# Nine products a chunk at the start of an attention kernel, one move ahead of a load, and one unit's moves into cells of their own

## The chip, the cores and the metric

The kernel runs on the eight cores of one Trainium2 chip. Each core computes 16 of the 128 batches and exchanges nothing with the others. The metric is the device time of the slowest core, in microseconds (us).

## What is computed

Attention over 128 tokens and 16 heads of 32 with a mask, a residual and a layer norm, all in float32:

```python
q, k, v = heads(x @ Wq + bq), heads(x @ Wk + bk), heads(x @ Wv + bv)
scores = einsum('bhqd,bhkd->bhqk', q, k) / sqrt(32)
scores = where(mask[:, None] == 0, -inf, scores)
out = einsum('bhqk,bhkd->bhqd', softmax(scores), v)
x = layernorm(x + (out merged over heads) @ Wo + bo)      # eps 1e-5, no gain, no bias
```

Here x is 128 x 128 x 512 and the mask 128 x 128 x 128.

## The kernel before

**Engines.** TensorE (PE) multiplies into PSUM banks; its weight loads stand in the profile as PEld. VectorE (DVE), ScalarE (ACT) and GpSimd (POOL) work beside it. SyncE (SP) issues DMAs; its issues stand in the profile as SPq, those of ACT as ACTq. The program of each engine is written out by hand in the order in which that engine runs it. Between engines only semaphores order the work, and an engine that waits holds up everything behind it in its own program.

**Tiling.** A group is four batches, 512 tokens. A unit is one group and four heads (`HC`, 128 of the 512 features). So a core has 4 groups x 4 units = 16 units, u = 0 to 15 (`LAST`). For each unit PE makes K and Q of four heads (`k_of`, `q_of`), 32 small score products (`scores_of`) and later the products of probabilities and V (`attention_out`); between them stand blocks of twelve products for V of one batch or for the output projection of one batch (`fill`, in slot A or B, one PSUM bank each, `pT_bank` 0 and 1). For float32 accuracy at the fast product rate each operand is split into a high and a low part, and each product is done in three passes over four chunks of 128 of the contraction (high by high, high by low, low by high): twelve products of 128 x 512.

**The start.** `early` holds x of group 0 and, for the K and Q of units 0 and 1, the columns of Wk and Wq, in four chunks. ACT rounds a chunk to its high parts (`xT_high`, `four_high`), DVE subtracts for the low parts (`xT_low`, `four_low`), and PE may then take the chunk. `first_products(c)` are the six products of chunk c for K and Q of unit 0; `second_products` are the twelve each for K and Q of unit 1, which need nothing but the same four chunks. `keep_clock(n)` issues n dummy products on an identity; each stands as two rows of the profile. ACT evicts K and Q from PSUM with their biases (`k_out`, `q_out`). Unit 1's K lies in `pT_bank` 0 and its Q in `pT_bank` 1, the banks of V's blocks A and B, so PE's first V block waits for K's eviction and the second for Q's.

**A unit's softmax.** DVE adds the mask to the scores (`masked_scores`) and takes the maxima, four heads at a time (i = 0 to 3, one batch each); ACT takes the exponentials and their sums (`exps`, four of 128 x 128 for each i); DVE inverts the sums, POOL multiplies, DVE transposes blocks of 32 x 32 inside `turned_probs` (`turn`), and DMAs move those blocks into the cells in which the whole matrix is transposed (`move_blocks`): a half is two batches, and each half goes as four DMAs (a = 0 to 3) of 128 KB from `turned_probs` into `probsT`. PE's `attention_out(u)` waits for each half (`moved`). A half may be moved only after `attention_out(u - 1)` has read `probsT` (the count `o_done`). ACT and DVE then evict the output as high and low parts (`oT_high`, `oT_low`).

**SP's queue.** In each round u of its loop SP issues, in this order, some loads and stores, the first half of unit u - 1, the loads of the next x chunks that are due (`splits_x`; each waits until POOL has taken the low part of the chunk whose cells it overwrites), the second half of unit u - 1, and a store. ACT reads an x chunk for its high part at the end of a unit, POOL for the low part at the start of the next.

**The end.** The second half of unit 14 goes half from SP and half from ACT (`shared_move`, `move_part`): ACT waits for unit 14's last turn and for attention of unit 13, issues parts 2 and 3, and goes on to `rows_high(FINAL + 3)` and unit 15's exponentials. `attention_out(14)` waits until all of unit 15's scores have been masked (it writes into a bank of scores). For batches 2 and 3 of unit 15, PE transposes instead (`probs_transposed`), behind DVE's own multiplication (`normalise`, which waits for late exponentials). Wv's high and low parts (`vo_hi[0]`, in the profile `wv_hi`) are last read by V's sixteenth block (`v_done`), in unit 13.

Of the kernel before, what the change touches and what calls it, by code (L numbers as in the profile page):

```python
# [8 lines left out]
F32 = mybir.dt.float32  # L9
# [5 lines left out]
P = 128  # L15
# [10 lines left out]
def gnn_attention(nc, early, xT, x, adj, Wk, Wq, Wv, Wo, bkqv, bo, out):  # L26
# [33 lines left out]
    with ExitStack() as ctx:  # L60
# [229 lines left out]
        def splits_x(u):  # L290

            return [(g, c) for g in range(2, NG) for c in range(KC)
                    if u == (KC - 1 + min(c, 2) if g == 2 else KC * (g - 1) - 2 + c)]
# [5 lines left out]
        def t_count(i):  # L299
            return i - GB // 2 + 1  # L300

        def probsT_blocks():

            return probsT[:].rearrange("p h q -> p (h q)").rearrange(
                "p (n a i j c) -> p n a i j c", n=2, a=P // BLK, i=GB // 2, j=HC)

        def move_part(eng, half, a):
            eng.dma_start(probsT_blocks()[:, half, a, :, :, :].rearrange("p i j c -> p (i j c)"),  # L308
                          turned_probs[BLK * a:BLK * (a + 1), half, :, :, :, :].rearrange(
                              "p b i j c -> p (b i j c)")).then_inc(moved[half], 16)  # L310

        def shared_move(u, half):

            return (u, half) == (LAST - 1, 1)

        block = ctx.enter_context(nc.Block())

# [1 line left out]
        @block.sync  # L319
        def _(sp):  # L320
            def load_x(g, c):
                if g == 2 and c < 2:
                    sp.wait_ge(w_lo_ready[O], c + 2)
                elif g >= 2:
                    sp.wait_ge(xT_lo_ready, KC * (g - 2) + c - 1)
                sp.dma_start(x_staged(g, c), xT[g, c]).then_inc(x_loaded[g % 2][c], 16)

            def move_blocks(u, half):
                sp.wait_ge(turned, GB * u + 2 * half + 2)
                if u == 0:  # L330
                    sp.wait_ge(w_lo_ready[V], KC)
                else:
                    sp.wait_ge(o_done, u)
                for a in range(2 if shared_move(u, half) else P // BLK):
                    move_part(sp, half, a)

            def load_first(c):
                sp.dma_start(first_staged(c, 0), early[c, 0]).then_inc(x_loaded[0][c], 16)
                sp.dma_start(first_staged(c, 1), early[c, 1]).then_inc(four_loaded[c], 16)

            def load_weight(w, dram, i):
                sp.dma_start(w_staged(w, i), dram[i]).then_inc(w_loaded[w][i], 16)

            def load_adj(b):
                sp.wait_ge(mask_ready, b - GB + 1)
                sp.dma_start(adj_in[:, b % GB, :], adj[b // GB, :, b % GB, :]).then_inc(adj_loaded[b % GB], 16)

            def load_rows(b):
                if b < GB:
                    sp.wait_ge(xT_lo_first, KC + b + 1)  # L350
                elif b < GB + 2:
                    sp.wait_ge(*((w_lo_ready[Q], split_count(Q, 3)) if b == GB else (w_lo_ready[O], 1)))
                upto(sp, rows_stored[row_slot(b)], 16 * (row_uses(b) - 1))
                sp.dma_start(row_cells(b), x[b]).then_inc(rows_loaded[row_slot(b)], 16)

            def store(b):
                sp.wait_ge(*final_count(b))
                sp.dma_start(out[b], row_cells(b)).then_inc(rows_stored[row_slot(b)], 16)

            for c in range(KC):  # L360
                load_first(c)
            sp.dma_start(bias_cols[:], bkqv).then_inc(biases_loaded, 16)
            sp.dma_start(adj_in[:], adj[0]).then_inc(first_adj_loaded, 16)
            for i in range(KC):
                load_weight(V, Wv, i)
            load_weight(K, Wk, 2)
            load_weight(Q, Wq, 2)
            load_weight(K, Wk, 3)
            load_weight(Q, Wq, 3)
            for c in range(KC):  # L370
                load_x(1, c)
            for i in range(KC):
                load_weight(O, Wo, i)
            for b in range(GB, 2 * GB):
                load_adj(b)
            sp.dma_start(bo_all[:], bo.partition_broadcast(P)).then_inc(bo_loaded, 16)
            for u in range(1, NU):
                if u >= KC and u + 4 < NB:
                    load_adj(u + 4)
                if 2 < u < FINAL - 1:  # L380
                    load_rows(u + 1)
                if u < LAST - 1 and o_batch(u - 1, A) is not None:
                    store(o_batch(u - 1, A))
                move_blocks(u - 1, 0)
                for g, c in splits_x(u - 1):
                    if c < 2:
                        load_x(g, c + 2)
                    elif g + 1 < NG:
                        load_x(g + 1, c - 2)
                move_blocks(u - 1, 1)  # L390
                if u == 2:
                    for b in range(GB):
                        load_rows(b)
                    load_x(2, 0)
                    load_x(2, 1)
                if u < LAST - 1 and o_batch(u - 1, B) is not None:
                    store(o_batch(u - 1, B))
                if u == FINAL:
                    for b in range(FINAL, NB):
                        load_rows(b)  # L400
            store(FINAL - GB)
            move_blocks(LAST, 0)
            sp.wait_ge(moved[0], 64 * NU)
            for b in range(FINAL - GB + 1, FINAL):
                store(b)
            store(FINAL)
            store(FINAL + 1)
            store(FINAL + 3)
            for slot in reversed(range(ROW_SLOTS)):
                sp.wait_ge(rows_stored[slot], 16 * len(range(slot, NB, ROW_SLOTS)))  # L410
# [158 lines left out]
        def _(act):  # L569
# [95 lines left out]
            for i in range(KC):  # L665
                w_high(V, i)
            k_out(1)
            exps(0, 0)
            q_out(1)
            exps(0, 1)  # L670
            evict_v(0, A)
            exps(0, 2)
# [31 lines left out]
            rows_high(FINAL + 1)  # L704
            rows_high(FINAL + 2)
            oT_high(LAST - 2)
            act.wait_ge(turned, GB * LAST)
            act.wait_ge(o_done, LAST - 1)
            for a in (2, 3):
                move_part(nc.scalar, 1, a)  # L710
            rows_high(FINAL + 3)
            exps(LAST, 0)
            exps(LAST, 1)
# [258 lines left out]
        def _(pe):  # L972
# [17 lines left out]
            def high_high(m, w, c):  # L990
                nc.tensor.matmul(qk_bank(m, w)[:], kq_hi[:, w, m, block_cols(c)], xT_hi[0][:, c, :],  # L991
                                 start=(c == 0), stop=False)
# [20 lines left out]
                low_high(0, K, c)  # L1013
                low_high(0, Q, c)

            def second_products(w):
                for c in range(KC):
                    high_high(1, w, c)
                    high_low(1, w, c)
                    low_high(1, w, c)  # L1020

            def project(u, which, done):

# [60 lines left out]
            def attention_out(u, half=None):  # L1084
                g, c = divmod(u, KC)
                pe.wait_ge(v_ready, GB * (g + 1))
                if u == 0:
                    pe.wait_ge(q_ready, 1)
                else:
                    pe.wait_ge(o_lo_ready, u)  # L1090
                if u == LAST - 1:
                    pe.wait_ge(masked, GB * NU)
                if u == LAST:
                    pe.wait_ge(y_added, FINAL)
                for i in range(GB) if half is None else (2 * half, 2 * half + 1):
                    if by_blocks(u, i):
                        pe.wait_ge(moved[i // 2], 64 * (u + 1))
                    else:
                        pe.wait_ge(pT_ready, t_count(i))
                    for j in range(HC):  # L1100
                        h = HC * c + j
                        right = (probsT_blocks()[:, i // 2, :, i % 2, j, :] if by_blocks(u, i)
                                 else probsT[:, HC * i + j, :])
                        last = nc.tensor.matmul(ot_bank(u, half)[DH * j:DH * (j + 1), i * S:(i + 1) * S],  # L1104
                                                v[:, (GB * g + i) % V_SLOTS, DH * h:DH * (h + 1)],
                                                right,
                                                start=True, stop=True, tile_position=(0, DH * j))
                last.then_inc(o_done, 1)
# [38 lines left out]

            pe.wait_ge(ident_ready, 1)
            keep_clock(WARM_UP)
            first_products(0)  # L1150
            keep_clock(4)
            for c in range(1, KC):
                first_products(c)
            second_products(K)
            scores_of(0)
            second_products(Q)
            fill(0, A)
            fill(0, B)
            for u in range(1, LAST):
# [78 lines left out]
```

## Time and profile before

| what | us |
|---|---|
| median of 3 runs | 231.81 (231.56 to 232.52) |
| the profiled execution | 232.54 |
| its span on the slowest core (core 3) | 230.7 |
| spans of the eight cores | 229.6 to 230.7 |
| PE busy | 221.3 (96%) |
| DVE busy | 182.1 (79%) |
| ACT busy | 163.6 (71%) |
| POOL busy | 136.9 (59%) |

The page and, where no other core is named, the rows below are of core 3. Times in rows count from the core's first instruction. A row of the order of time gives the start, the length, the engine, the line, the operation, the tiles (out<-in) and the shapes; in brackets stand the idle time before it and what ended it. Ends of PE's products are modelled and overlap the next product; the distance from start to start is what a product takes. "x4" after a row means that four instructions in a row are merged.

### The profile page before, as it was taken

Reading aid. Unit: us, or ns where it says so; the run is one execution under the profiler, and the core shown is the slowest. Engines: PE = TensorE matmul, PEld = TensorE weight load, DVE = VectorE, ACT = ScalarE, POOL = GpSimd, SP = SyncE. Lnnn points to the kernel's source line nnn. Section 1 sums busy time; section 2 is a strip of 40 time slices with the busy share of each in tenths; the row PEclk is TensorE's granted clock in tenths of the full one; section 3 lists DMA queues with packets and bytes.
Section 4 is the critical chain, followed back from the end, with each engine's and each line's share of the span. In section 5 each row is a group of like instructions: output and inputs, shape, how many; then the busy total and the mean of one; then the engine's idle time right before and its main releaser. Section 6 shows DMA issues by size and latency. Waiting matters only on the chain.

```text
span 230.7 us, 5366 instructions; the slowest of 8 cores (229.6 to 230.7 us)
## 1 busy us (share of the span) xinstructions
PE 221.3 (96%) x1832; PEld 177.7 (77%) x1832; DVE 182.1 (79%) x350; ACT 163.6 (71%) x622; POOL 136.9 (59%) x159
## 2 busy tenths in 40 slices
PE   7699999999999999999999999999999999999991
PEld 7478787787787878788787888878787887877770
DVE  1449499887797969997795959999696858989964
ACT  4466989796979784929488593929568491968943
POOL 1038766658556759694727449583517457897541
PEclk9999999999999999999999999999999999999999
DMA  6799716098948575667682564346254943517334
GB/s 149 245 336 317 183 32 152 16 187 236 267 118 170 136 187 109 177 174 191 166 173 99 128 121 92 91 149 140 63 126 134 226 96 62 124 34 198 91 136 182
DMA packets 29258, 34.69 MB, mean 150 GB/s; under 512 B 3376, under 2 KB 20784, under 8 KB 29232
## 3 DMA queue, kind: packets, MB, share of 16 engines
q1 hardware_dynamic: 28800, 33.84, 57.2%
q10 hardware_dynamic: 432, 0.52, 0.9%
q8 instruction: 14, 0.23, 0.5%
q14 instruction: 12, 0.10, 0.3%
HBM read 13.90 MB, written 4.19 MB: 78 GB/s over the span
## 4 chain that ended last, share of the span: by engine, by line
PE 77%; DVE 6%; DMA 5%; SPq 3%; ACT 3%; issue 3%; POOL 1%; ACTq 1%; DVEq 0%
PE pT_bank L980 32%; PE kq_bank L980 27%; PE scores L1073 7%; PE oy_bank L1104 6%; DMA probs<-early 3%; SPq L308 2%; DMA probsT<-turned_probs 2%; DVE probs L764 1%; ACT probs L622 1%; POOL probs L448 1%; PE pT_bank L991 1%; DVE moments L820 1%; PE pT_bank L995 1%; PE pT_bank L999 1%; DVE rows L814 1%
## 5 line engine op out<-in xcount | busy, mean ns | idle before, releaser
L622 ACT ACTIVATE probs<-probs,neg_max 128x128 f32<-128x128 f32 x256 | 99.1, 392 | 8.8 <-DVE neg_max L772 8.8
L448 POOL TENSOR_TENSOR probs<-probs,inv_sum 128x512 f32<-128x512 f32 x62 | 64.8, 1047 | 66.7 <-DVE inv_sum L784 66.6
L622 ACT ACTIVATION_READ_ACCUMULATOR probs<-probs,neg_max 128x1 f32 x256 | 49.1, 192 | 0.0
L791 DVE STREAM_TRANSPOSE turned_probs<-probs 128x512 f32<-128x512 f32 x62 | 42.9, 693 | 6.2 <-DMA probsT<-turned_probs 3.2
L764 DVE TENSOR_TENSOR probs<-scores,mask_add 128x512 f32<-128x512 f32 x64 | 42.9, 672 | 3.7 <-PE scores L1073 3.7
L772 DVE TENSOR_REDUCE neg_max<-probs 128x4 f32<-128x512 f32 x64 | 43.9, 685 | 2.1
L980 PE MATMUL kq_bank<-xT_hi,kq_hi 128*128 128x512 f32 x100 | 40.3, 403 | 0.0
L980 PE MATMUL kq_bank<-xT_lo,kq_hi 128*128 128x512 f32 x100 | 39.2, 392 | 0.0
L980 PE MATMUL kq_bank<-xT_hi,kq_lo 128*128 128x512 f32 x100 | 38.9, 389 | 0.0
L589 ACT ACTIVATE k_all<-kq_bank,bias_cols 128x512 f32<-128x512 f32 (+1 forms) x15 | 10.1, 672 | 33.2 <-PE kq_bank L980 31.6
L980 PE MATMUL pT_bank<-wv_hi,xT_hi 128*128 128x512 f32 x64 | 25.4, 397 | 0.0
L980 PE MATMUL pT_bank<-wv_lo,xT_hi 128*128 128x512 f32 x64 | 25.0, 391 | 0.0
L980 PE MATMUL pT_bank<-wv_hi,xT_lo 128*128 128x512 f32 x64 | 24.9, 389 | 0.0
L980 PEld LDWEIGHTS kq_bank<-xT_hi,kq_hi 128*128 128x128 f32 x100 | 18.8, 188 | 5.1
L980 PEld LDWEIGHTS kq_bank<-xT_hi,kq_lo 128*128 128x128 f32 x100 | 18.8, 188 | 4.2
L980 PEld LDWEIGHTS kq_bank<-xT_lo,kq_hi 128*128 128x128 f32 x100 | 18.8, 188 | 3.6
L434 POOL TENSOR_SCALAR mask_add<-adj_in 128x128 f32<-128x128 int32 x16 | 12.7, 799 | 13.4 <-DMA adj_in<-adj 13.4
L980 PE MATMUL pT_bank<-wo_hi,oT_hi 128*128 128x512 f32 x52 | 20.5, 393 | 0.0
L980 PE MATMUL pT_bank<-wo_lo,oT_hi 128*128 128x512 f32 x52 | 20.2, 389 | 0.0
L980 PE MATMUL pT_bank<-wo_hi,oT_lo 128*128 128x512 f32 x52 | 20.2, 389 | 0.0
L1073 PEld LDWEIGHTS scores<-k_all,q_all 32*128 32x128 f32 x512 | 15.7, 186 | 4.1 <-issue 4.1
L1073 PE MATMUL scores<-k_all,q_all 32*128 32x128 f32 x512 | 18.8, 283 | 0.0
(134 smaller groups left out, 373.3 us busy)
## 6 DMA issues: line engine op xcount, KB each, us to landing
probsT<-turned_probs SPq DMA_DIRECT2D x122, 128.0 KB, 2.7
rows<-x SPq DMA_DIRECT2D x16, 256.0 KB, 4.6
result<-rows SPq DMA_DIRECT2D x15, 256.0 KB, 2.4
probs<-early SPq DMA_DIRECT2D x8, 256.0 KB, 6.6
x_raw<-xT SPq DMA_DIRECT2D x8, 256.0 KB, 4.0
probsT<-Wv SPq DMA_DIRECT2D x4, 256.0 KB, 10.1
rows<-xT SPq DMA_DIRECT2D x4, 256.0 KB, 11.4
adj_in<-adj SPq DMA_DIRECT2D x12, 64.0 KB, 4.2
```

The costliest lines, as they stand in the source:

```text
L308: eng.dma_start(probsT_blocks()[:, half, a, :, :, :].rearrange("p i j c -> p (i j c)"), turned_probs[BLK * a:BLK * (a + 1), half, :, :, :, ...
L434: nc.gpsimd.tensor_scalar(mask_add[:, g % 2, i, :].rearrange("p (b r) -> p b r", r=BLK), adj_in[:, i, :].rearrange("p (r b) -> p b r", r=B ...
L448: nc.gpsimd.tensor_tensor(probs[two][:, heads(i), :], probs[two][:, heads(i), :], inv_sum[:, two, heads(i)].unsqueeze(2).broadcast_to([P, ...
L589: last = nc.scalar.activation(k_all[:, u % 2, :cut].rearrange("p (i b r) -> p i b r", b=P // BLK, r=BLK), qk_bank(u, K)[:, :cut].rearrange ...
L622: last = nc.scalar.activation(probs[two][:, h, :], probs[two][:, h, :], ACT.Exp, bias=neg_max[:, two, h:h + 1], accum_out=exp_sum[:, two, ...
L764: nc.vector.tensor_tensor(probs[u % 2][:, heads(i), :], scores[:, :, i * S:(i + 1) * S], mask_add[:, g % 2, i, :].unsqueeze(1).broadcast_t ...
L772: nc.vector.tensor_reduce(neg_max[:, two, heads(i)], probs[two][:, heads(i), :], axis=AX_X, op=ALU.max, negate=True).then_inc(max_ready, 1)
L791: nc.vector.transpose(turned_probs[:, half, :, i % 2, :, :].rearrange("p b j c -> p j b c"), probs[u % 2][:, heads(i), :].rearrange("p j ( ...
L814: nc.vector.tensor_tensor(row_cells(b), o_bank(b, slot), row_cells(b), ALU.add).then_inc(y_added, 1)
L980: last = nc.tensor.matmul(dst, left[a](c), right[b](c), start=(c == 0 and a == b), stop=(c == KC - 1 and a == 1))
L1073: last = nc.tensor.matmul(scores[:, j, cols], q_all[head, u % 2, cols], k_all[head, u % 2, cols], start=True, stop=True, tile_position=(DH ...
L1104: last = nc.tensor.matmul(ot_bank(u, half)[DH * j:DH * (j + 1), i * S:(i + 1) * S], v[:, (GB * g + i) % V_SLOTS, DH * h:DH * (h + 1)], rig ...
```

## The change

There are three edits.

1. **Start.** PE runs, for each chunk c, the six products of unit 0 and at once the three of unit 1's K; then all twelve of unit 1's Q; then scores of unit 0. The four dummies after chunk 0 are gone. On ACT, the eviction of unit 1's Q moves ahead of the first four exponentials of unit 0.
2. **Unit 4.** In SP's round u = 5 the second half of unit 4 is issued ahead of the x load.
3. **Unit 14.** Both halves of unit 14 go into `vo_hi[0]`, seen as float32, instead of `probsT`, and `attention_out(14)` reads them there. They wait for `v_done` of all 16 batches instead of `o_done`; unit 15's half waits for `o_done` of 14, not 15. All four parts of the second half go from SP; ACT's wait and its two issues are gone.

```diff
-        def probsT_blocks():
-
-            return probsT[:].rearrange("p h q -> p (h q)").rearrange(
-                "p (n a i j c) -> p n a i j c", n=2, a=P // BLK, i=GB // 2, j=HC)
...
-        def shared_move(u, half):
-
-            return (u, half) == (LAST - 1, 1)
+        def probsT_blocks(u):
+
+            cells = (vo_hi[0][:].bitcast(F32).rearrange("p k n -> p (k n)") if u == LAST - 1
+                     else probsT[:].rearrange("p h q -> p (h q)"))
+            return cells.rearrange("p (n a i j c) -> p n a i j c", n=2, a=P // BLK, i=GB // 2, j=HC)
...
                 if u == 0:
                     sp.wait_ge(w_lo_ready[V], KC)
+                elif u == LAST - 1:
+                    sp.wait_ge(v_done, NB)
                 else:
-                    sp.wait_ge(o_done, u)
-                for a in range(2 if shared_move(u, half) else P // BLK):
-                    move_part(sp, half, a)
+                    sp.wait_ge(o_done, min(u, LAST - 1))
+                for a in range(P // BLK):
+                    sp.dma_start(probsT_blocks(u)[:, half, a, :, :, :].rearrange("p i j c -> p (i j c)"),
...
                 move_blocks(u - 1, 0)
+                if u == KC + 1:
+                    move_blocks(u - 1, 1)
                 for g, c in splits_x(u - 1):
...
-                move_blocks(u - 1, 1)
+                if u != KC + 1:
+                    move_blocks(u - 1, 1)
...
             k_out(1)
+            q_out(1)
             exps(0, 0)
-            q_out(1)
             exps(0, 1)
...
             oT_high(LAST - 2)
-            act.wait_ge(turned, GB * LAST)
-            act.wait_ge(o_done, LAST - 1)
-            for a in (2, 3):
-                move_part(nc.scalar, 1, a)
             rows_high(FINAL + 3)
...
-            first_products(0)
-            keep_clock(4)
-            for c in range(1, KC):
+            for c in range(KC):
                 first_products(c)
-            second_products(K)
+                second_products(K, c)
+            for c in range(KC):
+                second_products(Q, c)
             scores_of(0)
-            second_products(Q)
             fill(0, A)
```

On PE, from the end of chunk 0 to the first product of chunk 1, before (the banks `kq_bank` and `oy_bank` are unit 0's K and Q, `pT_bank` is unit 1's):

```order
L999 MATMUL kq_bank<-xT_hi,kq_lo 128x512
L999 MATMUL oy_bank<-xT_hi,kq_lo 128x512
L1140 MATMUL scores<-ident 128x128 x4
L991 MATMUL kq_bank<-xT_hi,kq_hi 128x512
L991 MATMUL oy_bank<-xT_hi,kq_hi 128x512
```

The same place in the changed kernel:

```order
L994 MATMUL kq_bank<-xT_hi,kq_lo 128x512
L994 MATMUL oy_bank<-xT_hi,kq_lo 128x512
L986 MATMUL pT_bank<-xT_hi,kq_hi 128x512
L990 MATMUL pT_bank<-xT_lo,kq_hi 128x512
L994 MATMUL pT_bank<-xT_hi,kq_lo 128x512
L986 MATMUL kq_bank<-xT_hi,kq_hi 128x512
L986 MATMUL oy_bank<-xT_hi,kq_hi 128x512
```

Three products of unit 1's K have taken the place of the dummies, and the same three follow each later chunk.

On SP, the moves of unit 4 in round 5, before, with the semaphores that a row waits for:

```order
L308 DMA probsT<-turned_probs 128x1x256 [waits o_done,turned]
L308 DMA probsT<-turned_probs 128x1x256 x3
L326 DMA x_raw<-xT 128x512 [waits xT_lo_ready]
L308 DMA probsT<-turned_probs 128x1x256 [waits o_done,turned]
L308 DMA probsT<-turned_probs 128x1x256 x3
```

And in the changed kernel:

```order
L329 DMA probsT<-turned_probs 128x1x256 [waits o_done,turned]
L329 DMA probsT<-turned_probs 128x1x256 x3
L329 DMA probsT<-turned_probs 128x1x256 [waits o_done,turned]
L329 DMA probsT<-turned_probs 128x1x256 x3
L318 DMA x_raw<-xT 128x512 [waits xT_lo_ready]
```

The x load has gone behind the second half.

On ACT, from the output eviction of unit 13 to unit 15's first exponentials, before:

```order
L637 ACTIVATE oT_hi<-oy_bank,bias_cols 128x512 [waits y_done,o_done]
L308 DMA probsT<-turned_probs 128x1x256 [waits o_done,turned]
L308 DMA probsT<-turned_probs 128x1x256
L643 ACTIVATE xT_hi<-rows 128x512 [waits q_done,late_bo_added]
L622 ACTIVATE probs,exp_sum<-probs,neg_max 128x128 [waits max_ready]
```

And on SP in the changed kernel, unit 14's two halves:

```order
L329 DMA wv_hi<-turned_probs 128x1x256 [waits v_done,turned]
L329 DMA wv_hi<-turned_probs 128x1x256 x3
L329 DMA wv_hi<-turned_probs 128x1x256 [waits v_done,turned]
L329 DMA wv_hi<-turned_probs 128x1x256 x3
L354 DMA result<-rows 128x512 [waits normed]
```

The two DMAs have left ACT's program and stand as parts of the second half on SP, with other cells and another wait.

## Rows read from the trace of the kernel before

**Rows 1.** Spans of the cores, us, and mean granted clock.
```profile
core 2: 230.7 us, clock 1.000
```

**Rows 2.** The page's first part: busy us (share of the span) xinstructions.
```profile
PE 221.3 (96%) x1832; PEld 177.7 (77%) x1832; DVE 182.1 (79%) x350; ACT 163.6 (71%) x622; POOL 136.9 (59%) x159
```

**Rows 3.** PE of core 3 in order of time, start: start, us, what.
```profile
6.58 1.05 PE L1140 MATMUL scores<-ident 128*128 128x128 f32 x8
...
8.52 0.47 PE L991 MATMUL kq_bank<-xT_hi,kq_hi 128*128 128x512 f32 x1 [0.89 <-ACT kq_hi L576]
...
11.48 0.48 PE L991 MATMUL kq_bank<-xT_hi,kq_hi 128*128 128x512 f32 x1 [1.32 <-ACT kq_hi L576]
...
13.04 0.47 PE L991 MATMUL kq_bank<-xT_hi,kq_hi 128*128 128x512 f32 x1
...
14.49 0.40 PE L991 MATMUL pT_bank<-xT_hi,kq_hi 128*128 128x512 f32 x1
...
17.33 1.17 PE L1073 MATMUL scores<-k_all,q_all 32*128 32x128 f32 x32
...
21.28 0.39 PE L980 MATMUL pT_bank<-wv_hi,xT_hi 128*128 128x512 f32 x1
```

**Rows 4.** Order of time, PE of core 3, around unit 4's attention.
```profile
85.11 0.64 PE L1104 MATMUL oy_bank<-probsT,v 128*32 128x128 f32 x16 [0.39 <-DMA probsT<-turned_probs]
```

**Rows 5.** Order of time, PE of core 3, end.
```profile
211.47 0.39 PE L980 MATMUL pT_bank<-wo_hi,oT_lo 128*128 128x512 f32 x1
...
212.01 1.14 PE L1104 MATMUL scores<-probsT,v 128*32 128x128 f32 x32
...
215.75 0.39 PE L980 MATMUL scores<-wo_hi,oT_lo 128*128 128x512 f32 x1
...
216.26 0.66 PE L1080 MATMUL oy_bank<-ident,probs 128*128 128x128 f32 x4
```

**Rows 6.** Order of time, PE of core 2, chunks 2 and 3.
```profile
11.80 0.47 PE L991 MATMUL kq_bank<-xT_hi,kq_hi 128*128 128x512 f32 x1 [1.66 <-ACT kq_hi L576]
...
13.25 0.40 PE L991 MATMUL kq_bank<-xT_hi,kq_hi 128*128 128x512 f32 x1
```

**Rows 7.** Order of time, DVE of core 3, Wv's low parts.
```profile
16.35 2.50 DVE L740 TENSOR_TENSOR wv_lo<-probsT,wv_hi 128x512 fp32r<-128x512 f32 x4 [2.44 <-ACT wv_hi L572]
```

**Rows 8.** Order of time, ACT of core 3, units 0 and 1.
```profile
20.20 0.40 ACT L622 ACTIVATE probs<-probs,neg_max 128x128 f32<-128x128 f32 x1 [1.75 <-DVE neg_max L772]
...
21.76 0.67 ACT L602 ACTIVATE q_all<-pT_bank,scaled_bias 128x512 f32<-128x512 f32 x1
...
27.78 0.58 ACT L612 ACTIVATE v<-pT_bank 128x512 f32<-128x512 f32 x1
```

**Rows 9.** Order of time, SP of core 3, units 4 and 5.
```profile
75.83 3.33 SPq L308 DMA_DIRECT2D probsT<-turned_probs  x4
79.20 0.59 SPq L326 DMA_DIRECT2D x_raw<-xT  x1
79.89 2.44 SPq L308 DMA_DIRECT2D probsT<-turned_probs  x4
```

**Rows 10.** Chain that ended last, core 3: start, us, what.
```profile
81.74 3.33 DMA probsT<-turned_probs
```

**Rows 11.** Waits of PE of core 2: us in total, times, longest us.
```profile
PE oy_bank L1104 <- DMA probsT<-turned_probs: 0.3, 1, 0.3
```

**Rows 12.** Order of time, POOL of core 3, unit 6.
```profile
89.26 2.55 POOL L426 TENSOR_TENSOR xT_lo<-x_raw,xT_hi 128x512 fp32r<-128x512 f32 x2
```

**Rows 13.** Order of time, ACT of core 3, unit 14.
```profile
206.73 1.32 ACTq L308 DMA_DIRECT2D probsT<-turned_probs  x2
```

**Rows 14.** Order of time, DVE of core 3, unit 15.
```profile
207.31 0.69 DVE L772 TENSOR_REDUCE neg_max<-probs 128x4 f32<-128x512 f32 x1
...
210.36 0.18 DVE L784 RECIPROCAL inv_sum<-exp_sum 128x4 f32<-128x4 f32 x1 [0.52 <-ACT probs L622]
210.47 1.29 DVE L764 TENSOR_TENSOR probs<-scores,mask_add 128x512 f32<-128x512 f32 x2
```

More of the change, by code:

```diff
@@ L300, in t_count @@
             return i - GB // 2 + 1
-        def probsT_blocks():
-            return probsT[:].rearrange("p h q -> p (h q)").rearrange(
-                "p (n a i j c) -> p n a i j c", n=2, a=P // BLK, i=GB // 2, j=HC)
[L307 to L310, printed above, removed]
-        def shared_move(u, half):
-            return (u, half) == (LAST - 1, 1)
+        def probsT_blocks(u):
+            cells = (vo_hi[0][:].bitcast(F32).rearrange("p k n -> p (k n)") if u == LAST - 1
+                     else probsT[:].rearrange("p h q -> p (h q)"))
+            return cells.rearrange("p (n a i j c) -> p n a i j c", n=2, a=P // BLK, i=GB // 2, j=HC)
         block = ctx.enter_context(nc.Block())
@@ L331, in move_blocks @@
                     sp.wait_ge(w_lo_ready[V], KC)
-                else:
-                    sp.wait_ge(o_done, u)
-                for a in range(2 if shared_move(u, half) else P // BLK):
-                    move_part(sp, half, a)
+                elif u == LAST - 1:
+                    sp.wait_ge(v_done, NB)
+                else:
+                    sp.wait_ge(o_done, min(u, LAST - 1))
+                for a in range(P // BLK):
+                    sp.dma_start(probsT_blocks(u)[:, half, a, :, :, :].rearrange("p i j c -> p (i j c)"),
+                                 turned_probs[BLK * a:BLK * (a + 1), half, :, :, :, :].rearrange(
+                                     "p b i j c -> p (b i j c)")).then_inc(moved[half], 16)
             def load_first(c):
@@ L1014, in first_products, with second_products @@
                 low_high(0, Q, c)
[L1016 to L1020, printed above, removed]
+            def second_products(w, c):
+                high_high(1, w, c)
+                high_low(1, w, c)
+                low_high(1, w, c)
             def project(u, which, done):
@@ L1101, in attention_out @@
                         h = HC * c + j
-                        right = (probsT_blocks()[:, i // 2, :, i % 2, j, :] if by_blocks(u, i)
+                        right = (probsT_blocks(u)[:, i // 2, :, i % 2, j, :] if by_blocks(u, i)
                                  else probsT[:, HC * i + j, :])
```

## The prediction, made before the changed kernel had run

> **What bounds the kernel now.** I read the spans of all cores first, then the page's busy table, then the order of time on TensorE (PE), and only then the engines that PE waits for. The slowest cores need 230.7 us; core 2 is one of them, at a mean granted clock of 1.000 [rows 1]. PE is busy 221.3 us of that [rows 2], and from the fourth chunk of the input on it runs nearly without a hole. So a microsecond is worth something only where PE stands idle, and there are four such places. Two are at the start: core 3's PE waits 0.89 us for chunk 1 and 1.32 us for chunk 2 [rows 3]. One is in the middle: 0.39 us for unit 4's turned probabilities [rows 4]. One is at the end: two starts, at 212.01 and 216.26, come 0.54 and 0.51 us after the row before them [rows 5], where 0.30 would do (below). Everything else is off the path: whatever shifts PE at the start shifts the whole kernel, as long as the other engines come along.
>
> **Part 1, the start.** Six products of a chunk take 14.49 - 13.04 = 1.45 us, twelve of unit 1 take 17.33 - 14.49 = 2.84 [rows 3]; so a product is 0.23 and a change to another kind 0.07. Before, PE ran six products a chunk (unit 0's K and Q), four dummies of 1.05 us in all after chunk 0 [rows 3], and with the last chunk done unit 1's twelve K products, scores of unit 0 and twelve Q products. Now unit 1's three K products of a chunk (0.69) stand behind its six, the dummies go, and scores stand behind Q. On core 3, chunk 0 ends at 6.58, its K products at 7.27. Chunk 1 comes at 8.52 as before and is done at 10.66; chunk 2 comes at 11.48 and is done at 13.62; chunk 3, which started at 13.04, waits until 13.62 and is 0.58 late. Only three K products are behind chunk 3, not twelve: 9 x 0.23 = 2.07 less 0.58 leaves **1.5 us gained**. Scores come at 13.62 + 1.45 + 0.69 + 2.76 + 0.07 = 18.6, unit 0's first V product, at 21.28 before [rows 3], at 19.8. On core 2, chunk 2 comes at 11.80 and chunk 3 ran at 13.25 [rows 6]; now 11.80 + 2.14 = 13.94, 0.69 late: **1.4 us gained**. Bounds: 2.07 where chunk 3 comes later than PE is done, 0.69 where only chunk 0's K products find a hole. Both cores' own rows lie in the upper half, so I take 1.4 to 1.5. The dummies cost nothing before and nothing now: they stood in the hole.
>
> What is late next? Scores of unit 0 end at 18.6 + 1.17 instead of 18.5. DVE could mask them before only behind Wv's four low parts, which ended at 16.35 + 2.50 = 18.85 [rows 7]; so the masking, and ACT's first exponential behind it, at 20.20 after 1.75 us of idle time [rows 8], come about 1.0 us later. Were unit 1's Q still evicted behind these four exponentials (20.20 to 21.76), PE would have to wait for that bank at its second V block, 2.8 us after 19.8. Moved ahead, the eviction (0.67 us [rows 8]) lies in the 1.75 us of idle time and costs nothing; if that cover went, it would push the exponentials back by its length. The K eviction ahead of it ended at 20.20 - 1.75 = 18.45; 0.6 late with chunk 3 it is done at 19.05, and PE asks for its bank at 19.8. ACT's second V eviction ran from 27.78 to 28.36 [rows 8]; it comes 1.0 later for the exponentials and 0.6 earlier because the Q eviction has left that stretch, so it is done at 28.8. PE asks for it 24 V products, scores and 12 K products (5.5 + 1.2 + 2.8) after 19.8, at 29.3. So the covers are 0.7 and 0.5 us, and nothing is charged.
>
> **Part 2, unit 4's second move.** SP issues four moves of the first half at 75.83, the x load at 79.20, four moves of the second half at 79.89 [rows 9]. The last of them goes out at 81.74 and lands 3.33 us later [rows 10]; PE has waited 0.39 us [rows 4], core 2's 0.3 [rows 11]. Moved ahead of the load, the four go out 0.69 us earlier and land at 84.4, while PE asks at 85.11 - 0.39 = 84.7. So the stall goes whole, with 0.3 to spare: **0.39 (core 3), 0.3 (core 2)**. The bounds are that and nothing, if the landing and not the place in the queue is what is slow; I take the first, since the issue times carry it. The x load goes out 2.45 us later, at 81.65, and lands near 85 (3.33 later; it is twice as large as a move, so perhaps 86). Its readers are ACT and then POOL, and POOL takes up its two chunks only from 89.26 [rows 12]: 3 us of cover. On ACT, unit 4's output eviction queues behind it and may come 1 us late; DVE's low part and masking of unit 6 queue behind that, and PE needs these only at its next scores, a whole unit later. No charge; without that cover it would cost up to 1 us.
>
> **Part 3, unit 14's moves.** They go to Wv's high parts, which no product reads any more, so the first half need not wait for attention of unit 13, and all four parts of the second half go from SP. What counts is ACT: it waited for unit 14's last turn, issued two moves from 206.73 on for 1.32 us [rows 13], and only then came to unit 15's exponentials. DVE stood 0.52 us for those at 210.36; the last masking of unit 15 behind that (210.47 plus 1.29 = 211.76 [rows 14]) let PE's attention of unit 14 go at 212.01. Without the two issues the exponentials are held by unit 15's first maxima alone, which are done at 207.31 + 0.69 = 208.0 [rows 14], and four of them (1.56) are done at 209.6; the 0.52 goes, and masking is done at 211.24. PE's product before starts at 211.47 [rows 5], so PE goes at 211.77: **0.24 gained**. The transposes at 216.26 hang on the same chain (DVE's late multiplication, 0.5 earlier too); the product before them starts at 215.75 [rows 5], so they could go at 216.05: 0.21 more, **0.45 in all**. Against it: SP now issues four parts from 206.7, at 2.44 / 4 = 0.61 us each [rows 9]; the last goes at 208.55 and lands, by the 3.33 us of [rows 10], at 211.9. PE reads that half 0.57 us after 211.77. Cover: 0.4 us. At the pace of the moves of 75.83 (3.33 / 4 = 0.83 [rows 9]) the last lands at 212.5 and 0.2 of the 0.45 is lost. Bounds 0.2 and 0.45; I take 0.45, since with the first half gone early SP has nothing else to issue there.
>
> **Sum.** Core 3: 1.5 + 0.39 + 0.45 = 2.3. Core 2: 1.4 + 0.3 + 0.45 = 2.1. The slowest core sets the time, and core 2 becomes it: **-2.1 us**. The profiled execution took 232.54 us, 1.84 more than its span; the median of the runs is 231.81. What lies outside the span doesn't change, so I take the 2.1 off the median: **229.7 us**, 0.9% faster. Beyond about 0.5% (1.2 us) a measurement of this kernel can tell a difference from none.
>
> **Rivals.**
> *A. The other engines don't come along* (12%). ACT's queue gains only about 1.0 us by unit 1 (the second V eviction even loses 0.4) where PE gains 1.4 to 1.5. If one of the covers is thinner than worked out, PE waits there and gives back about 0.5: 230.2. Against it: each cover exceeds what is asked.
> *B. The moves come no earlier where it counts* (12%). Unit 4's or unit 14's second half lands as late as before; then unit 14's new place only changes where the data lie. Left are 1.4 of the start and some 0.2 of the end: 230.2. For it: the margins are 0.3 and 0.4 us on landings of 3.33. Against it: both are issued earlier or as early as before.
> *C. The chunks bunch* (9%). If chunks 1 to 3 come close together on the slowest core, the nine products push chunk 3 back: 0.7 at the start and half of the rest, 0.4, give 230.7, within 0.5%.
> *D. PE's clock drops* (5%), slower. Without the four dummies PE is idle from 7.27 to 8.52, 1.25 us instead of 0.89. If it fell from 2.4 to 1.2 GHz there, a product would cost 0.46 instead of 0.23. The wait for chunk 2 (11.48 - 10.66 = 0.8) hides three or four slow ones; with the 18 of chunks 1 and 2 slow, chunk 3 starts at 8.52 + 18 x 0.46 = 16.8 instead of 13.6, 3.2 lost against 2.1 gained: 232.9. It decides from about 13 slow products on. Against it: chunk 2 followed 1.32 us of idle time, and chunk 3 behind it still ran its six in 1.45 us [rows 3].
> The Trainium skill, TensorE: Matmul & The Clock Gate, Part 1, says that the slow clock is the default and that steady activity releases it. By that rule taking out work that only kept PE busy speaks against this change, and the time would be D's; the rows show a hole of D's length without a loss, so it has D's chance and no more.
>
> **How the numbers follow.** Forecast 62%, A 12, B 12, C 9, D 5. Faster than 230.65: the forecast and most of A and B: 0.79. Within 0.5%: C and the rest of A and B: 0.16. Slower: D: 0.05. The range's lower end takes a start of 2.07 with both other gains whole, 231.81 - 2.9 = 228.9; the upper end takes in A, B and C: 230.8.
>
> **What would show it.** In the changed profile: nine products a chunk on PE, V's first product on core 3 near 19.8, and no PE wait from there to 84; none on moved probabilities near 83; the x load's chunk evicted late on ACT with no PE wait behind; unit 15's exponentials right behind DVE's first maxima; attention of unit 14 right behind the product before it. Wrong would be: PE waiting on an ACT eviction between 18 and 30, products 0.46 apart after chunk 0, or attention of unit 14 split by a wait for its second half.

## The result, and the profile after

The changed kernel took **251.31 us** (median; 250.77 to 251.44) where the kernel before took 231.78 beside it: a ratio of **1.083, interval 1.080 to 1.087**, 8% slower where 0.9% faster was forecast. The first view to read is again the spans of the cores, of the changed kernel:

```profile
core 3: 228.0 us, clock 0.995
...
core 5: 227.1 us, clock 0.998
core 6: 248.7 us, clock 0.874
core 7: 248.6 us, clock 0.873
```

Six cores need 227 to 228 us, where the slowest needed 230.7 before [rows 1]; cores 6 and 7 need 21 more. They differ in the last column, the mean granted clock. The page of core 7 has it over time, in 40 slices, after its busy row, which answers to [rows 2]:

```profile
PE 241.8 (97%) x1824; PEld 195.8 (79%) x1824; DVE 183.2 (74%) x350; ACT 165.0 (66%) x622; POOL 136.4 (55%) x159
...
PEclk9988888888888888888888888888999999999997
```

PE is busy 20.5 us longer with eight rows fewer (the four dummies stood as two rows each). The stretches of core 7 (us, PE busy and count, granted clock, DMA share, GB/s):

```profile
0.00:13.00 13.00, 11.47 (x47) 1.00 0.82 225
13.00:100.00 87.00, 87.00 (x653) 0.81 0.63 155
100.00:172.00 72.00, 72.00 (x544) 0.81 0.49 122
172.00:174.00 2.00, 2.00 (x10) 0.85 0.72 161
174.00:250.00 76.00, 69.33 (x577) 0.97 0.47 121
```

and the same of core 3 in the same execution:

```profile
13.00:100.00 87.00, 87.00 (x758) 1.00 0.65 175
```

From 13 us on core 7 is granted 0.81 of the clock, for 160 us, and then all of it again. PE is busy throughout, as on core 3, and does 653 instructions where core 3 does 758. In order of time on PE, core 7, the fall itself (start, us, what):

```profile
12.37 0.39 PE L994 MATMUL pT_bank<-xT_hi,kq_lo 128*128 128x512 f32 x1
12.60 0.39 PE L986 MATMUL kq_bank<-xT_hi,kq_hi 128*128 128x512 f32 x1
12.83 0.41 PE L986 MATMUL oy_bank<-xT_hi,kq_hi 128*128 128x512 f32 x1
13.07 0.43 PE L990 MATMUL kq_bank<-xT_lo,kq_hi 128*128 128x512 f32 x1
13.33 0.43 PE L990 MATMUL oy_bank<-xT_lo,kq_hi 128*128 128x512 f32 x1
13.59 0.43 PE L994 MATMUL kq_bank<-xT_hi,kq_lo 128*128 128x512 f32 x1
```

A product comes every 0.23 us ahead of 13.07 and every 0.263 behind it, in the middle of chunk 3. Of 160 us at that rate 160 x (1 - 0.227 / 0.263) = 21.9 are lost; the spans of cores 7 and 5 differ by 21.5. So **the whole loss is the clock of two cores**; PE of core 7 waited for no engine and no DMA but, as before, 1.5 us for the identity at the very start.

In each of those six executions at least one neighbouring pair of cores (0 and 1, 2 and 3, 4 and 5, 6 and 7) was in this state: one pair in three of them, two in one, all four in two. Both cores of a pair always go together. I call that a **fall** (a pair with a mean clock of 0.871 to 0.881; it costs 20 to 22 us, and one pair is enough). Rarer is another disturbance, of a whole die and at other clocks (254 to 264 us, 8 executions of 246, two of the ten of the moves alone and one of the 99 of the kernel before among them); it is counted neither as a fall nor in the times without one.

### The profile page after: what moved, and what is told of

Read it like the earlier page. It is cut to its first block, busy times and chain, and to the rows that moved or that the text cites. A ratio compares the mean times of both kernels' runs of the same rounds, so it can differ in the third digit from the quotient of the medians.

```text
span 248.6 us, 5349 instructions; the slowest of 8 cores (226.9 to 248.7 us)
## 1 busy us (share of the span) xinstructions
PE 241.8 (97%) x1824; PEld 195.8 (79%) x1824; DVE 183.2 (74%) x350; ACT 165.0 (66%) x622; POOL 136.4 (55%) x159
## 4 chain that ended last, share of the span: by engine, by line
PE 96%; DVE 2%; ACT 1%; issue 0%; POOL 0%; POOLq 0%; ACTq 0%
PE pT_bank L975 39%; PE kq_bank L975 33%; PE scores L1067 8%; PE oy_bank L1098 6%; PE scores L975 2%; PE scores L1134 2%; PE pT_bank L986 1%; PE pT_bank L994 1%; PE pT_bank L990 1%; PE scores L1098 1%; DVE moments L818 1%; PE kq_bank L986 1%; PE kq_bank L990 0%; PE oy_bank L986 0%; PE oy_bank L990 0%; PE oy_bank L994 0%
## 5 line engine op out<-in xcount | busy, mean ns | idle before, releaser
L975 PE MATMUL kq_bank<-xT_hi,kq_hi 128*128 128x512 f32 x100 | 43.4, 434 | 0.0
L975 PE MATMUL kq_bank<-xT_lo,kq_hi 128*128 128x512 f32 x100 | 42.1, 421 | 0.0
L975 PE MATMUL kq_bank<-xT_hi,kq_lo 128*128 128x512 f32 x100 | 42.0, 420 | 0.0
L975 PE MATMUL pT_bank<-wv_hi,xT_hi 128*128 128x512 f32 x64 | 27.6, 431 | 0.0
L975 PE MATMUL pT_bank<-wv_hi,xT_lo 128*128 128x512 f32 x64 | 27.0, 422 | 0.0
L975 PEld LDWEIGHTS kq_bank<-xT_hi,kq_lo 128*128 128x128 f32 x100 | 20.9, 209 | 4.4
L975 PEld LDWEIGHTS kq_bank<-xT_lo,kq_hi 128*128 128x128 f32 x100 | 21.0, 210 | 3.9
L1067 PEld LDWEIGHTS scores<-k_all,q_all 32*128 32x128 f32 x512 | 17.9, 209 | 4.6 <-issue 4.2
L975 PE MATMUL pT_bank<-wo_lo,oT_hi 128*128 128x512 f32 x52 | 21.5, 413 | 0.0
L975 PE MATMUL pT_bank<-wo_hi,oT_lo 128*128 128x512 f32 x52 | 21.5, 413 | 0.0
L1067 PE MATMUL scores<-k_all,q_all 32*128 32x128 f32 x512 | 21.2, 308 | 0.0
L779 DVE RECIPROCAL inv_sum<-exp_sum 128x4 f32<-128x4 f32 x64 | 10.8, 169 | 13.7 <-ACT probs L621 13.2
```

What stands on the lines that cost most here:

```text
L779: nc.vector.reciprocal(inv_sum[:, two, heads(i)], exp_sum[:, two, heads(i)]).then_inc(inv_ready, 1)
L975: last = nc.tensor.matmul(dst, left[a](c), right[b](c), start=(c == 0 and a == b), stop=(c == KC - 1 and a == 1))
L1067: last = nc.tensor.matmul(scores[:, j, cols], q_all[head, u % 2, cols], k_all[head, u % 2, cols], start=True, stop=True, tile_position=(DH ...
```

## The experiments

Counts of falls are counts of executions. Times "without a fall" are medians of the others. A letter in an expectation (P, H, M, O, Q, C) stands for the theory in brackets behind it; C there is not the prediction's C.

**The moves alone** (the start as before, parts 2 and 3 as changed):

```diff
-            for c in range(KC):
+            first_products(0)
+            keep_clock(4)
+            for c in range(1, KC):
                 first_products(c)
-                second_products(K, c)
             for c in range(KC):
-                second_products(Q, c)
+                second_products(K, c)
             scores_of(0)
+            for c in range(KC):
+                second_products(Q, c)
```

> The changed kernel with the start of the kernel before: six products a chunk, four dummies, scores ahead of Q, and Q's eviction behind the first exponentials; unit 4's move and unit 14's cells stay changed. Theory 1 (the start without holes makes the limiter cut PE's clock to 0.81 on pairs of cores): granted clock about 1.00 on all cores all through, spans 229.9 to 230.2, time 231.0 (before less 0.3 to 0.4 at unit 4 and 0.45 at the end). Theory 2 (the clock falls on this chip now whatever the kernel, or because of the moves): a pair of cores at about 0.875 mean clock, 250.

Measured: 231.36 us against 231.88, ratio 0.998 (0.997 to 0.999); no fall in 10, all on one chip.

**The start alone** (the kernel before with the changed loop on PE, and q_out(1) ahead of exps(0, 0) on ACT), three times, on three chips:

> The kernel before with the new start alone: nine products a chunk, no dummies, scores behind Q, Q's eviction ahead of the exponentials. Theory 1: a pair of cores or more falls to 0.81 near 13 us for about 159 us, time 251; undisturbed cores have spans of 228.2 to 229. If the moves were the cause: clock 1.00 everywhere, 230.2 to 230.5.

> The kernel before with the new start alone, again: 2 of 20 pairs fell. Theory H: falls as often as in the changed kernel (4 pairs of 10), most executions near 252, the others at 230.7. Rival C (it needs the start and the moves): hardly any, median 230.7.

> The new start alone, on two other chips 6 of 68 pair executions. Theory H (the weight of the unbroken products up to 13 us, where it does the same as the changed kernel): as often as the changed kernel beside it, most executions near 252. Rival C (the start together with the moves): 1 pair in 10, median 230.7.

Measured: 230.97, 230.76 and 230.72 us, 230.59 without a fall, ratio 0.995 (0.993 to 0.996 in the first); falls in 2 of 5, 4 of 12 and 1 of 6.

**K early in chunk 0 alone** (no dummies, unit 1's K products of chunks 1 to 3 behind chunk 3):

```diff
-            for c in range(KC):
+            first_products(0)
+            second_products(K, 0)
+            for c in range(1, KC):
                 first_products(c)
+            for c in range(1, KC):
                 second_products(K, c)
```

> The changed kernel, but only chunk 0 has its three K products of unit 1 behind it; the other nine come after chunk 3, so PE's holes ahead of chunks 1 and 2 stay (about 1.2 and 1.3 us). No dummies, scores behind Q. Theory 1 in its form 'the holes between the chunks keep the clock': clock 1.00, gain 0.7 at the start and 0.75 later, time 230.3. Theory 3 (what trips it is the long run without scores between, or the missing dummies): clock falls, 250 or more.

Measured: 230.74 us, ratio 0.995 (0.993 to 0.996), no fall in 4.

**Scores ahead of Q** (nine a chunk, but scores_of(0) ahead of unit 1's Q, and q_out(1) behind exps(0, 0) on ACT), three times:

> The changed kernel with scores of unit 0 ahead of Q again (and Q's eviction behind the first exponentials, as before); nine products a chunk stay. Theory 1: the fall stands near 13 us, ahead of the scores in either place, so it stays: 251. Theory 3 (the long run of products up to the scores): clock 1.00, about 229.8 to 230.5, as PE may wait up to 1 us for ACT's evictions.

> The changed kernel with scores of unit 0 ahead of unit 1's Q and its Q evicted behind the exponentials, again: no pair fell in 16 pair executions, though PE does the same as in the changed kernel up to 15 us. Theory H: the falls come near 13 us, so the order behind cannot matter: about as often as in the changed kernel, most executions near 251, the others at 230.7. Rival Q (what follows in the stretch of 15 to 20 us decides, as PE waits 0.6 us for the evicted Q there): no fall again, 230.6 to 231.0.

> The changed kernel with scores ahead of Q, on two other chips 3 of 64 pair executions. It has the moves of the changed kernel, and does the same on PE up to 15 us. Theory H: as often as the changed kernel beside it. Rival C (start with moves): also as often. Rival Q (the stretch of 15 to 20 us, where PE pauses 0.6 us here, counts too): 1 pair in 20, median 231.0.

Measured: 230.68, 231.03 and 230.95 us, 230.83 without a fall; falls in 0 of 4, 2 of 12 and 2 of 12. PE waits 0.6 us for unit 0's evicted Q here (only three products stand between that Q and the scores), and it is 0.6 slower than the changed kernel without a fall.

**The changed kernel itself**, twice more, on chips 8 and 2:

> The changed kernel itself, once more. In its six executions 13 of 24 neighbouring pairs of cores (0 and 1, 2 and 3, ...) fell to a granted clock of 0.81 near 13 us and took 249 us; of the start-only kernel, with the same work on PE up to 18 us, 2 of 20 pairs fell, of the kernel with scores ahead of Q none of 16. Theory P (a pair falls when neither of its two cores has paused since the input's first chunk; in the profile 6 and 7 had no pause and fell, 0 to 3 paused 0.5 to 0.9 us and did not): some executions again near 251 and some near 230.0, by how early chunk 1 happens to land on each pair; in the profile every fallen pair has no pause, every pair with a pause stays at 0.99. Rival M (a matter of that chip or that moment): no execution falls, all at 230.0. Rival C (the start together with the moves): 251 in every execution.

> The changed kernel, beside the next three on one chip. So far 22 of its 56 pair executions fell to a mean clock near 0.875, on two chips. If that is the kernel's own: again 3 to 5 pairs in 10, nearly every execution near 251. If it is the chip's: as often as the start alone beside it.

Measured: first 251.02 us (229.93 to 251.44), falls in 7 of 8; then 230.29 (229.62 to 251.41), falls in 3 of 7, ratio without them **0.993 (0.991 to 0.995)**. In the first trace cores 4 and 5 fell, though core 4 had paused 0.5 us ahead of chunk 1; a pause on one core doesn't save the pair. Nor does the lack of one fell it: in the first trace of the changed kernel cores 4 and 5 had no pause either and kept a mean clock of 0.998, which spoke against theory P from the start. All five executions without a fall, 229.62 to 230.29, are faster than every execution of the kernel before (231.22 at least).

**The pause filled with light work**, in the changed kernel (above) and in the kernel before (below):

```diff
                 second_products(K, c)
+                if c == 0:
+                    keep_clock(8)
```

```diff
-            keep_clock(4)
+            keep_clock(11)
             for c in range(1, KC):
                 first_products(c)
+                if c == 1:
+                    keep_clock(4)
```

> The changed kernel with eight dummy products (2.1 us) on PE behind chunk 0's nine, where it waited up to 2.0 us for chunk 1. No core can pause between chunk 0 and Q. Theory P: all four pairs fall in nearly every execution, 250 to 252 us, granted clock 0.81 from about 13 us on. Rival M: as the changed kernel beside it. Rival D (the clock suffers from a pause, as my prediction had it): no fall, 230.0 to 230.5, since the pause is filled.

> The kernel before with dummies in its two pauses at the start: eleven instead of four behind chunk 0 and four behind chunk 1 (2.9 and 1.05 us). No product, move or eviction stands elsewhere. Theory P: pairs fall here too, 251 to 254 us, at 0.81 from about 13 us on. If it needs the real products of unit 1 and not merely a busy PE: no fall, 231.9 to 232.5. Rival M: as the kernel before, 232.

Measured: 230.94 us with falls in 2 of 10; 233.51 with none in 10, ratio 1.007 (1.005 to 1.009). Theory P is out: in the traced execution one core paused 0.3 us and the others not at all, and pairs fell less often than in the changed kernel on the same chip (7 of 8).

**The pause filled with real products** (in place of the dummies, nine behind chunk 0's nine; in the kernel before thirteen and four):

```diff
+            def heavy(count):
+                for _ in range(count):
+                    nc.tensor.matmul(scores[:, 0, :], kq_hi[:, K, 0, block_cols(0)], xT_hi[0][:, 0, :], start=True, stop=True)
```

> As the kernel with eight dummies behind chunk 0's nine products, but what fills the pause are nine real products of chunk 0 (2.07 us at 0.23), written where the scores come later and never read. The dummies are identity by identity in 0.26 us each; with them pairs fell in 2 of 40 pair executions, in the changed kernel, with pauses, in 22 of 56. Theory H (what lets a pair fall is the weight of the products up to 13 us, unbroken by a pause or by lighter work): 250 to 252 us in every execution, most pairs down, 0.81 from near 12 us. Rival O (weight has nothing to do with it, the order or the timing of the products does): as with the dummies, 230.6 to 231.0 us and falls in about one execution of five.

> The kernel before with real products of chunk 0 in its two pauses, thirteen (3.0 us) behind chunk 0 and four (0.92) behind chunk 1, in place of the dummies, which left all 40 pairs at full clock at 233.5. Theory H: pairs fall, 252 to 254 us. Rival O: 233 to 234 with no fall, since products, moves and evictions stand in the order of before.

Measured: 251.86 us with falls in 3 of 4; 244.43 with falls in 2 of 4, where the kernel before beside them had 1 in 23 and the start alone 4 in 12. This speaks for H, weakly: it is eight executions on one chip, and the light filling ran on another.

**The pause kept** (chunk 0's K products behind chunk 1's six), four times, on two chips:

```diff
-            for c in range(KC):
+            first_products(0)
+            for c in range(1, KC):
                 first_products(c)
+                if c == 1:
+                    second_products(K, 0)
                 second_products(K, c)
```

> The changed kernel with unit 1's three K products of chunk 0 taken behind chunk 1's six, so that PE pauses 1.8 to 2.9 us after chunk 0 on every core, as it does not in the changed kernel. The rest is the changed kernel. Theory P: no pair falls, 229.9 to 230.7 us (chunk 2 is 0.7 later behind the three, chunk 3 does not notice much). Rival C: 251. Rival M: as the changed kernel beside it. Rival D: the long pause lowers the clock, over 232.

> The changed kernel with chunk 0's K products behind chunk 1's six, so that PE pauses after chunk 0: no pair at 0.875 in 48 pair executions, two executions with a whole die down, as the kernel before has them too. Theory H: again none, 230.3 to 230.9 in nearly all. If the pause does not matter: as often as the changed kernel beside it.

> The version with the pause kept, loaded twice on one chip (this and the next). On one chip none of its 12 executions fell to 0.875 on a pair, on another all 8 did. If the chip decides: this and the next fall alike. If it is the load of the program: one may fall in nearly all of its executions and the other in none. If it is chance in each execution: both in about 8 of 20.

> The same kernel, loaded once more on the same chip. As in the run before if the chip decides, free of it if the load does.

Measured: 230.66 us, no fall in 12; on the other chip 251.9, 251.95 and 251.85, falls in 8 of 8, 6 of 7 and 5 of 6. Three loads of the program on that chip behaved alike, so the load doesn't decide, and a pause is no protection. In the first trace on that other chip, core 4, stretches as above, of PE alone:

```profile
8.00:9.00 1.00, 0.37 (x2) 1.00 0.50 135
...
13.00:14.00 1.00, 1.00 (x6) 0.85 1.09 391
14.00:15.00 1.00, 1.00 (x6) 0.81 0.90 336
```

PE stood most of the ninth microsecond and fell within the fourteenth all the same.

Put together, executions with a fall of all, by chip (in the first comparison the chip isn't recorded):

| kernel | first | chip 1 | chip 2 | chip 6 | chip 8 |
|---|---|---|---|---|---|
| before | 0 of 6 | 0 of 14 | 6 of 27 | 1 of 23 | 0 of 29 |
| moves alone | | 0 of 10 | | | |
| changed | 6 of 6 | | 3 of 7 | | 7 of 8 |
| start alone | | 2 of 5 | 1 of 6 | 4 of 12 | |
| scores ahead | | 0 of 4 | 2 of 12 | 2 of 12 | |
| K early in chunk 0 | | 0 of 4 | | | |
| pause kept | | | 19 of 21 | | 0 of 12 |
| light fill, changed / before | | | | | 2 of 10 / 0 of 10 |
| real fill, changed / before | | | | 3 of 4 / 2 of 4 | |

**Shown**: the loss is the fall, and the changed kernel falls more often than the kernel before beside it, in 6 of 6 against 0 of 6 and in 7 of 8 against 0 of 29. On chip 2 the two can't be told apart (3 of 7 against 5 of 17 beside it). In all it is 16 of 21 against 7 of 99. Filling a pause doesn't prevent falls, and leaving one doesn't.

**Likely**: that the start brings them and not the moves. The start alone fell in 2 of 5 against 0 of 14 and in 4 of 12 against 1 of 23, though on chip 2 in 1 of 6 against 5 of 17; the moves alone in none of 10, on a chip where the changed kernel itself never ran.

**Argued, not shown**: that more real products ahead of 13 us make falls more frequent. For it stand the eight executions with the real fill; against it, scores ahead of Q, which does the same on PE until 15 us, when a fall has come, and fell in only 4 of 28. The one chip that it shares with the changed kernel gives 2 of 12 against 3 of 7, too few to tell, so the difference may be the chips'.

**Open**: what in an order of products makes a pair fall. The chip seems to have a say, and not by being good or bad: the pause kept fell on chip 2 and not on chip 8, the changed kernel less on 2 than on 8. All runs on chip 8 were made together, so chip and moment aren't separated there.

## Why the prediction was wrong, point by point

**The step that failed is the clock, in "The sum" and in rival D.** Every term of the sum was read off one execution at full clock [rows 1], and I took that clock for a property of the kernel. It is one of the execution: the kernel before ran 91 of 99 executions at it (six of them known by their time alone), the changed kernel 5 of 21. The only clock loss that I weighed was the fall to 1.2 GHz after a pause (D), and what I held against it, a pause of 1.32 us without a loss [rows 3], is true and doesn't bear on this: the granted clock fell under load, to 0.81 and not to 0.50, and stayed there for 160 us. The term stood at 0, with D beside it at 5% and 1.1 us above the kernel before; on core 7 of the first trace it measured +21.5 us, and a fall came in 16 of 21 executions.

The Trainium skill, TensorE: Matmul & The Clock Gate, Part 1, also says that a limiter takes a whole die to 13/16 of the clock once three of its cores run dense matmuls, and holds it while the load lasts. The traces agree on the level (0.81). They differ in that pairs of cores fall as a rule and a whole die rarely (8 executions of 246), that the full clock is back at 172 to 174 us under the same load, and that the kernel before keeps eight busy cores at full clock in most executions. By that rule both kernels would run at 0.81, so it doesn't tell them apart; that the fall seen here is this limiter is not shown.

A clock that falls under load, in either kernel, should have been a rival with a price of its own.

**Without a fall the mechanisms came, and two terms were off.** The trace of the changed kernel's last run has none. Its slowest core is core 1:

```profile
core 1: 228.3 us, clock 0.998
```

Order of time, PE of core 1, against [rows 3] and [rows 5]:

```profile
9.61 0.47 PE L986 MATMUL kq_bank<-xT_hi,kq_hi 128*128 128x512 f32 x1 [1.98 <-ACT kq_hi L575]
...
11.76 0.39 PE L986 MATMUL kq_bank<-xT_hi,kq_hi 128*128 128x512 f32 x1
...
13.81 0.39 PE L986 MATMUL kq_bank<-xT_hi,kq_hi 128*128 128x512 f32 x1
...
18.66 1.17 PE L1067 MATMUL scores<-k_all,q_all 32*128 32x128 f32 x32
19.76 0.50 PE L975 MATMUL pT_bank<-wv_hi,xT_hi 128*128 128x512 f32 x1
...
82.69 1.08 PE L1098 MATMUL oy_bank<-probsT,v 128*32 128x128 f32 x32
...
209.53 0.39 PE L975 MATMUL pT_bank<-wo_hi,oT_lo 128*128 128x512 f32 x1
209.85 1.08 PE L1098 MATMUL scores<-wv_hi,v 128*32 128x128 f32 x32
...
213.49 0.39 PE L975 MATMUL scores<-wo_hi,oT_lo 128*128 128x512 f32 x1
213.71 0.62 PE L1074 MATMUL oy_bank<-ident,probs 128*128 128x128 f32 x4
```

and all its waits:

```profile
PE kq_bank L986 <- ACT kq_hi L575: 2.0, 1, 2.0
PE scores L1134 <- POOL ident L492: 1.5, 1, 1.5
```

- *Part 1.* Nine products take 2.05 to 2.15 us, and chunks 2 and 3 follow without a wait. V's first product comes at 19.76 (forecast 19.8, before 21.28), but from other arrivals: chunk 1 came at 9.61, 1.1 later than on core 3 before, and nothing is waited for behind it. That is rival C, on this core: in the old order V would come at 9.61 + 30 x 0.227 + (21.28 - 17.33) = 20.4 (an estimate), so the new one gains 0.6 here (C's price was 0.7). That V came near the forecast is thus partly luck. On core 3, in the first trace, it was 19.66, again with chunk 1 late, at 9.50. Over all eight cores V's first product came at 20.45 to 21.40 before and at 18.58 to 19.76 in this trace. Over the executions without a fall the start alone gave 231.87 - 230.59 = 1.3 in time, forecast 1.4 to 1.5; chunk 0's three products alone, beside the moves, 231.31 - 230.74 = 0.6 (the lower bound was 0.69).
- *The covers*, rows of ACT, core 1:

```profile
19.01 0.69 ACT L601 ACTIVATE q_all<-pT_bank,scaled_bias 128x512 f32<-128x512 f32 x1
21.40 0.40 ACT L621 ACTIVATE probs<-probs,neg_max 128x128 f32<-128x128 f32 x1 [1.70 <-DVE neg_max L767]
...
28.06 0.59 ACT L611 ACTIVATE v<-pT_bank 128x512 f32<-128x512 f32 x1
...
206.09 0.40 ACT L621 ACTIVATE probs<-probs,neg_max 128x128 f32<-128x128 f32 x1 [1.70 <-DVE neg_max L767]
```

  Unit 1's Q is evicted ahead of the exponentials, which still wait 1.70 us; the second V eviction ends at 28.65, PE asks for its bank at 29.38. No wait: rival A didn't come.
- *Part 2.* Unit 4's attention is one row of 32, with no wait where 0.39 stood [rows 4]. Rival B didn't come.
- *Part 3.* Attention of unit 14 starts 0.32 behind the product before it, not 0.54 [rows 5], the transposes 0.22, not 0.51: 0.22 + 0.29 = 0.51, forecast 0.45. Unit 15's exponentials are held by DVE's maxima alone (the row of 206.09), as forecast.
- *What lies outside the span.* I let it stand at 1.84. It is 1.79 us in the median of the kernel before and 1.78 in the start alone, but **2.02** in the changed kernel and 2.04 in the moves alone. The other kernels with the moves have 2.0 to 2.1, those without 1.8. So it belongs to the moves, and costs 0.23; why wasn't tried. The median span of the slowest core without a fall fell by 1.9 (230.1 to 228.2, forecast 2.1) and the time by 1.65 (231.87 to 230.22, forecast 2.1).
- *Rival D*'s fall occurs, but in another kernel, and with 8 slow products instead of the 18 that were priced. With the pause kept, stretches of core 4 in its first trace, PE alone:

```profile
9.00:10.00 1.00, 0.57 (x2) 0.87 1.00 333
10.00:11.00 1.00, 1.00 (x4) 0.50 1.08 340
...
12.00:13.00 1.00, 1.00 (x4) 0.50 0.84 301
13.00:14.00 1.00, 1.00 (x5) 0.92 1.01 352
```

  PE had stood still from 7.3 to 9.43, and from 9.73 on eight products came 0.42 apart; this core needs 230.3 us, the others at most 228.6. In the changed kernel no core without a fall has a mean clock below 0.990.

## What to carry to other kernels

Read the granted clock of every core and of several executions before summing microseconds; a mean of 1.000 in one trace holds for that execution. Where a kernel keeps all cores' PE busy, a change that packs the start more densely needs a rival for the clock under load, priced at the rate that such a stretch shows (here 14% of 160 us, ten times what the change could gain). Look at each core's span before the slowest: six good cores and a bad pair are another finding than eight cores 1% off; and time a candidate on more than one chip, since the same kernel fell in none of 12 executions on one and in 19 of 21 on the next.

## What the runs showed of the hardware that was not expected

- The cores fall by neighbouring pairs, both within half a microsecond, to a granted clock of 0.81. In the eighteen fallen cores of the traces (the changed kernel and the pause kept) the fall began between 11.5 and 14.75 us and ended between 172 and 174. No fall of the kernel before was traced.
- At 0.81 a 128x512 product takes 0.263 us instead of 0.227, 16% more, where the clock ratio alone would make it 23%. Time multiplied by clock is 0.21 at 0.81 and at 0.50 (0.42 us), and 0.227 at full clock: there a product pays some 0.014 us that it doesn't pay at the lower clocks.
- Dummies of identity by identity and real products in the same pauses went with different counts of falls: 2 of 10 and 0 of 10 executions with the ones, 3 of 4 and 2 of 4 with the others. The ones ran on chip 8 and the others on chip 6, so that the products are the reason is not shown.
- PE's first products after the warm-up ran 0.42 apart on most cores, in both kernels, until a moment between 5 and 8 us that differed by core and execution, though the granted clock of these stretches reads 1.00. Chunk 0's cost in [rows 3], 0.23 a product from the second on, was that of a core without this.
